# Norm factors as powers on GpSimd, routing cut into pieces, loads and diagonals moved in a layernorm, attention and mixture-of-experts kernel

### Which function is being tuned?

```python
def _layernorm(x, axis=-1, eps=1e-05):
    m = jnp.mean(x, axis=axis, keepdims=True)
    v = jnp.var(x, axis=axis, keepdims=True)
    return (x - m) / jnp.sqrt(v + eps)
...
    xn = _layernorm(x, axis=-1)                      # x: (8, 256, 256)
    # attention part s, on xn
    h = layernorm(xn) * ln_w + ln_b
    Q, K, V = split(h @ W_in + b_in)                 # W_in: 256 x 768
    Q, K = rope_half(Q), rope_half(K)
    A = sum(K / norm(K) * V, over the sequence)
    s = (A[:, None, :] * Q) @ W_out + b_out + xn
    # mixture of experts g, on xn
    probs = softmax(xn @ gate_weight.T)              # 8 experts
    top_v, top_i = top_k(probs, 2); top_v = top_v / sum(top_v)
    y = sum over the two experts of top_v * ((silu(gate) * up) @ down.T)
    #   gate, up = split(xn @ gate_up_proj.T)        # 256 -> 2 x 512, down: 512 -> 256
    return x + s * silu(y)
```

### Which lines change?

The norms' factors are computed by GpSimd as powers of -0.5 (instead of square roots on ScalarE and reciprocals on VectorE), the second routing weight by a power of e, and the router weight and the norm's weight and bias come in one transfer from ScalarE's queue. VectorE's and ScalarE's work in the front stage stands in a new order, and ScalarE copies the logits out of PSUM. The routing is cut into pieces that stand between the first batches' attention work; its rank products go to another bank, and are copied out. The first two row loads stand ahead of a weight load and of its wait; the diagonals are built after the weights of experts 5 and 6. The names `small_in`, `ranks`, `var1`, `var2`, `halves`, `base_e` and `minus1` are new tiles.

```diff
...
 EPS = 1e-5
-WARM = 16
+WARM = 12
 GROUPS = (range(0, 2), range(2, 4), range(4, 8), range(8, 12), range(12, 16))
 NORM_RING = 6
 RW = 2
 CREDIT = 16
+POOL_TILES = 12
 XA_PIECES = 4
 FIRST_GU = 4
 FIRST_PARTS = 6
+DIAGONALS_AFTER = {5: range(0, NT // 2), 6: range(NT // 2, NT)}
 ADD_AFTER = {1: range(0, 4), 2: range(4, 8), 3: range(8, 12), 4: range(12, 16)}
...
             load_piece(0)
-            sp.dma_start(ident, consts[:, C_IDENT:C_IDENT + P]).then_inc(s_ident, 16)
             load_piece(1)
-            sp.dma_start(wgate[:, :, :], w_gate).then_inc(s_wg, 16)
             load_piece(2)
-            sp.dma_start(lnwb[:, 0, :], ln_w).then_inc(s_small, 16)
-            sp.dma_start(lnwb[:, 1, :], ln_b).then_inc(s_small, 16)
-            sp.dma_start(brow, b_in).then_inc(s_small, 16)
             sp.dma_start(win[:, :, :], w_in).then_inc(s_win, 16)
...
             sp.dma_start(st_gu[:, :, :], w_gu[:, 1, :, :]).then_inc(s_stgu1, 16)
+            sp.wait_ge(s_scat, 16 * TOPK * NT)
+            for j in range(2):
+                load(j, j % 2)
             sp.wait_ge(s_first_lo, FIRST_PARTS)
             sp.dma_start(st_dn, w_dn[:, 1, :, :]).then_inc(s_stdn1, 16)
-            sp.wait_ge(s_scat, 16 * TOPK * NT)
-            for j in range(4):
+            for j in range(2, 4):
                 load(j, j % 2)
...
             pool.memset(ones[:, :], 1.0).then_inc(s_ones, 1)
-            pool.memset(eps1[:, :], EPS)
-            pool.memset(eps2[:, :], EPS * EPS)
-            pool.memset(inv_d[:, :], 1.0 / D).then_inc(s_fill, 1)
-            def normalise(n):
-                pool.wait_ge(s_nb, n + 1)
-                for t in GROUPS[n]:
-                    ins = pool.tensor_scalar(xn[:, t, :], xs[:, t, :], mv[:, t, 0:1], rst[:, 1, t:t + 1],
-                                             ALU.subtract, ALU.mult)
-                ins.then_inc(s_xn, 1)
-            for n in range(len(GROUPS) - 1):
-                normalise(n)
+            pool.memset(inv_d[:, :], 1.0 / D)
+            pool.memset(halves[:, :], -0.5)
+            pool.memset(base_e[:, :], math.e)
+            pool.memset(minus1[:, :], -1.0).then_inc(s_fill, 1)
+            pool.wait_ge(s_fill, 1)
+            def factors(n):
+                g = slice(GROUPS[n].start, GROUPS[n].stop)
+                many = g.stop - g.start
+                pool.wait_ge(s_mv, n + 1)
+                link(pool.tensor_scalar(var2[:, g], mv[:, g, 1], 1.0 + EPS, EPS * EPS, ALU.mult, ALU.add))
+                link(pool.tensor_tensor(rst[:, 0, g], var2[:, g], halves[:, 0:1].broadcast_to([P, many]), ALU.pow))
+                link(pool.tensor_tensor(nb0[:, g], mv[:, g, 0], rst[:, 0, g], ALU.mult))
+                pool.tensor_scalar(nb[:, g], nb0[:, g], -1.0, 1.0, ALU.mult, ALU.add).then_inc(s_nb, 1)
+            for n in range(len(GROUPS)):
+                factors(n)
+            link(pool.tensor_scalar(var1[:, :], mv[:, :, 1], EPS, None, ALU.add))
+            link(pool.tensor_tensor(rst[:, 1, :], var1[:, :], halves[:, 0:1].broadcast_to([P, NT]), ALU.pow))
+            link(pool.tensor_tensor(nb1[:, :], mv[:, :, 0], rst[:, 1, :], ALU.mult))
+            pool.tensor_scalar(nb1[:, :], nb1[:, :], -1.0, None, ALU.mult).then_inc(s_nb1, 1)
+            link(pool.tensor_tensor(std2[:, :], var2[:, :], rst[:, 0, :], ALU.mult))
+            pool.tensor_tensor(dev2[:, :], std2[:, :], rst[:, 1, :], ALU.mult).then_inc(s_dev, 1)
+            for t in range(POOL_TILES):
+                pool.tensor_scalar(xn[:, t, :], xs[:, t, :], mv[:, t, 0:1], rst[:, 1, t:t + 1],
+                                   ALU.subtract, ALU.mult).then_inc(s_xn, 1)
             pool.wait_ge(s_slots, 1)
             pool.wait_ge(s_zfill, 16)
             for t in range(NT):
-                if group_of(t) < len(GROUPS) - 1:
-                    pool.wait_ge(s_xn, group_of(t) + 1)
+                if t < POOL_TILES:
+                    pool.wait_ge(s_xn, t + 1)
                 else:
-                    pool.wait_ge(s_xn_act, t - GROUPS[-1].start + 1)
+                    pool.wait_ge(s_xn_act, t - POOL_TILES + 1)
                 for c in range(TOPK):
...
                                ).then_inc(s_xa, 16)
+            def diagonals(tiles):
+                pool.wait_ge(s_wts, 2)
+                for t in tiles:
+                    for c in range(TOPK):
+                        ins = pool.tensor_scalar(diag[:, t, c, :], ident, wts[:, c, t:t + 1], None, ALU.mult)
+                ins.then_inc(s_diag, 1)
+            def weights():
+                m2, larger, ahead, more, ex = (rt[:, n, :] for n in (2, 4, 5, 6, 7))
+                pool.wait_ge(s_ahead, 1)
+                link(pool.tensor_tensor(ex, base_e[:, 0:1].broadcast_to([P, NT]), m2, ALU.pow))
+                link(pool.tensor_scalar(larger, ex, 1.0, None, ALU.add))
+                link(pool.tensor_tensor(larger, larger, minus1[:, 0:1].broadcast_to([P, NT]), ALU.pow))
+                link(pool.tensor_tensor(ex, ex, larger, ALU.mult))
+                link(pool.tensor_tensor(more, larger, ex, ALU.subtract))
+                link(pool.tensor_tensor(more, more, ahead, ALU.mult))
+                pool.tensor_tensor(wts[:, 0, :], ex, more, ALU.add).then_inc(s_wts, 1)
+                pool.tensor_tensor(wts[:, 1, :], larger, more, ALU.subtract).then_inc(s_wts, 1)
             def ended(e):
...
                     add_input(ADD_AFTER[e])
+                if e == 1:
+                    weights()
+                if e in DIAGONALS_AFTER:
+                    diagonals(DIAGONALS_AFTER[e])
                 if e >= E - XA_PIECES:
...
                 pool.sem_inc(s_stored, 1)
...
-            ins.then_inc(s_diag, 1)
             stored(E - 2)
...
                 act.activation(hT_h[:, b, :, :, :], bank[b % 3][:, :], ACT.Copy).then_inc(s_hTh, 1)
-            act.wait_ge(s_fill, 1)
+            act.dma_start(small_in[:, :], small_w).then_inc(s_small, 16)
+            act.dma_start(ident, consts[:, C_IDENT:C_IDENT + P]).then_inc(s_ident, 16)
+            act.dma_start(brow, b_in).then_inc(s_brow, 16)
             act.wait_ge(s_ones, 1)
             act.activation(unused[:, :], ones[:, 0:1], ACT.Sqrt)
-            deviations(0)
+            def logits_out(q):
+                act.wait_ge(s_logit, q + 1)
+                act.activation(lT[:, q, :], bank[5 + q % 2][0:E, :], ACT.Copy).then_inc(s_lT, 1)
             normalise(0); normalise(1)
-            deviations(1)
-            normalise(2); normalise(3)
             act.wait_ge(s_gc, 1)
             act.activation(wg_h[:, :, :], wgc[:, :, :], ACT.Copy).then_inc(s_wgs, 1)
+            normalise(2); normalise(3)
             turned_high(0)
             act.wait_ge(s_lnd, 1)
             act.activation(lnd_b[:, :, :],
                            lnd[:, :].rearrange("p (k a) -> p k a", a=1).broadcast_to([P, KD, P]),
                            ACT.Copy, scale=1.0 / D).then_inc(s_lndb, 1)
-            deviations(2)
+            turned_high(1)
             normalise(4); normalise(5)
-            turned_high(1)
             normalise(6); normalise(7)
-            deviations(3)
             turned_high(2)
             normalise(8); normalise(9)
             turned_high(3)
+            logits_out(0)
             normalise(10); normalise(11)
-            deviations(4)
             turned_high(4)
             normalise(12); normalise(13)
             turned_high(5)
+            act.wait_ge(s_wf, 1)
+            act.activation(win_h[:, :, :], winf[:, :, :], ACT.Copy).then_inc(s_wh, 1)
+            logits_out(1)
             normalise(14); normalise(15)
             turned_high(6)
             turned_high(7)
-            act.wait_ge(s_wf, 1)
-            act.activation(win_h[:, :, :], winf[:, :, :], ACT.Copy).then_inc(s_wh, 1)
+            logits_out(2)
             act.wait_ge(s_wout, 16)
             act.activation(wout_h[:, :, :], wout, ACT.Copy).then_inc(s_oh, 1)
-            act.wait_ge(s_second, 1)
-            act.activation(ex[:, :], rt[:, 2, :], ACT.Exp).then_inc(s_exp, 1)
-            act.activation(unused[:, :], ones[:, 0:1], ACT.Sqrt)
+            logits_out(3)
             def normalise_rows(t):
...
             def gate_sums():
-                pe.wait_ge(s_wg, 16)
+                pe.wait_ge(s_small, 16)
                 for k in range(KD):
                     ins = pe.matmul(bank[7][:, 0:E], ones[:, :], wgate[:, k, :], start=(k == 0), stop=(k == KD - 1))
                 ins.then_inc(s_gsum, 1)
-            def shift(o, lo, hi):
+            def shift(lo, hi, part):
+                o = bank[3][:, 0:D] if lo else bank[4][:, :]
                 pe.wait_ge(s_lndb, 1)
                 pe.wait_ge(s_win, 16)
-                pe.wait_ge(s_small, 16 * 3)
-                for k in range(KD):
-                    pe.matmul(o, lnd_b[:, k, :], win[:, k, lo:hi], start=(k == 0), stop=False)
-                pe.matmul(o, inv_d[:, :], brow[:, lo:hi], start=False, stop=True).then_inc(s_shift, 1)
+                if part < KD:
```

(204 more changed lines are left out.)

47 lines of the change are left out of this document (8 added, 39 removed).

### What does the profiler show before the change?

The page is one execution under the profiler, slowest core; times in us unless marked ns, Lnnn a source line. Parts: engine busy times, 40 slices in busy tenths (PEclk is TensorE's granted clock), DMA queues, the critical chain, the costliest instruction groups (busy, mean ns, idle before and its releaser), DMA issues.

```text
span 328.2 us, 6606 instructions
## 1 busy us (share of the span) xinstructions
PE 301.1 (92%) x1800; PEld 257.9 (79%) x1801; DVE 147.7 (45%) x351; ACT 130.8 (40%) x308; POOL 217.5 (66%) x193
## 2 busy tenths in 40 slices
PE   8797969999948999999999999999999999997864
PEld 8464859889937789888988988988988988986531
DVE  2777967877741333333233243243343333320435
ACT  3765235666524243343334334334334324331211
POOL 2970057777239902994999978809809999777770
PEclk9999999999985999999999999999999999999965
DMA  6999012322522521271271562551552222345474
GB/s 197 367 384 340 9 64 96 110 101 98 176 69 75 196 64 48 58 245 48 60 243 48 176 174 71 178 184 56 182 177 64 71 89 64 111 125 133 130 219 130
DMA packets 27662, 44.57 MB, mean 136 GB/s; under 512 B 3329, under 2 KB 22657, under 8 KB 26626
## 3 DMA queue, kind: packets, MB, share of 16 engines
q1 hardware_dynamic: 22274, 24.49, 22.7%
q0 software_dynamic: 5376, 19.93, 19.4%
HBM read 27.89 MB, written 16.52 MB: 135 GB/s over the span
## 4 chain that ended last, share of the span: by engine, by line
PE 68%; POOL 9%; DVE 9%; issue 6%; ACT 3%; DMA 3%; POOLq 1%; SPq 0%; ACTq 0%
PE bank L798 30%; PE bank L818 14%; PE bank L729 7%; POOL hT L434 4%; PE bank L807 4%; PE bank L760 3%; POOL hT L440 3%; PE bank L769 2%; PE bank L742 2%; POOL xn L427 2%; PE bank L890 2%; DMA hT<-rows,slots_i 1%; PE bank L748 1%; DMA xs<-in_x 1%; DVE bns L904 1%
## 5 line engine op out<-in xcount | busy, mean ns | idle before, releaser
L798 PE MATMUL bank<-gu_h,parts_j 128*128 x312 | 102.6, 411 | 0.0
L798 PEld LDWEIGHTS bank<-gu_h,parts_j 128*128 128x128 f32 x312 | 56.6, 192 | 11.0
L798 PE MATMUL bank<-gu_l,parts_j 128*128 x156 | 62.2, 399 | 0.0
L818 PE MATMUL bank<-dn_h,parts_j 128*128 x312 | 57.3, 280 | 1.6 <-DVE parts_j L1137 1.6
L368 POOL TENSOR_TENSOR gu_h<-st_gu,ones 128x2048 fp32r<-128x2048 f32 x7 | 25.2, 3596 | 50.4 <-PE bank L818 39.5
L1137 DVE TENSOR_TENSOR parts_j<-bank,parts_j 128x512 fp32r<-128x512 f32 x39 | 27.0, 691 | 69.7 <-ACT parts_j L600 69.7
L818 PEld LDWEIGHTS bank<-dn_h,parts_j 128*128 128x128 f32 x312 | 50.7, 188 | 5.3 <-issue 1.8
L357 POOL DMA_INDIRECT rows<-xn,slots_i x32 | 32.1, 1003 | 30.2 <-DVE slots_i L1065 20.8
L1132 DVE TENSOR_TENSOR work_j<-bank,work_j 128x512 f32<-128x512 f32 x39 | 27.0, 691 | 54.1 <-PE bank L798 54.1
L605 ACT ACTIVATE work_j<-bank 128x256 f32<-128x256 f32 x39 | 14.9, 383 | 87.3 <-PE bank L818 87.3
L818 PE MATMUL bank<-dn_l,parts_j 128*128 x156 | 44.2, 283 | 0.0
(11 more groups left out here) (150 smaller groups left out, 490.8 us busy)
## 6 DMA issues: line engine op xcount, KB each, us to landing
st_gu<-in_w_gu POOLq DMA_DIRECT2D x6, 1024.0 KB, 5.2
rows<-parts_j SPq DMA_DIRECT2D x1, 4992.0 KB, 22.0
work_j<-rows SPq DMA_DIRECT2D x39, 128.0 KB, 2.1
rows<-work_j SPq DMA_DIRECT2D x39, 128.0 KB, 1.7
work_j<-in_w_dn POOLq DMA_DIRECT2D x6, 512.0 KB, 4.4
st_gu<-in_w_gu SPq DMA_DIRECT2D x2, 1024.0 KB, 14.7
work_a<-in_x POOLq DMA_DIRECT2D x4, 512.0 KB, 5.0
result<-xs SPq DMA_DIRECT2D x8, 256.0 KB, 2.5
```

The costliest lines, as they stand in the source:

```text
L798: ins = pe.matmul(bank[2 * up + u][:, :], a[:, u, k, :], c, start=(n == 0), stop=(n == 3 * KD - 1))
L818: ins = pe.matmul(bank[6][:, 0:D], a[:, u, c, :], b_, start=(n == 0), stop=(n == 3 * KI - 1))
```

### How long did it take before?

| what | us |
|---|---|
| median of 3 runs | 331.14 (329.2 to 331.18) |
| the profiled execution's own time | 331.03 |
| its span | 328.2 |
| TensorE matmul busy | 301.1 (92%) |
| GpSimd busy | 217.5 (66%) |
| VectorE busy | 147.7 (45%) |
| ScalarE busy | 130.8 (40%) |
| last two jobs' results copied out of PSUM, at | 294.91 and 298.63 |
| first issue of the second gather, at | 299.55 |

### What did the forecast say?

The end is set from the start to the first expert job and in the final gathers, with expert jobs bound by TensorE unchanged: 331.1 - 6.5 - 4 = 320.6 us, range 316 to 325.5.

### Did it help?

The edit saved 5.1% of the run time.

| what | before | after |
|---|---|---|
| median, us (4 executions each) | 331.16 (329.2 to 331.59) | 314.21 (312.95 to 315.88) |
| ratio after to before, 95% interval | | 0.949 (0.943 to 0.956) |
| the profiled execution's own time, us | 331.03 | 315.41 |
| its span, us | 328.2 | 313.6 |
| first expert product starts, us | 102.28 | 95.03 |

The ratios are taken over the executions within 1.5% of each kernel's fastest (two of the six of the kernel with the routing in one piece lie above that), the medians over all.

A forecast was written before the change was run, and what follows sets the result against it.

The forecast's parts named there:

- The term at the end: Final gathers: diagonals moved into GpSimd's pauses after experts 5 and 6 start the first gather earlier; 4 us taken.
- the store in the chain of waits: Before the final gathers: last store the first gather needs lands at 273.1, GpSimd issues at 279.36; 6 us less.
- 2 us in case the second gather had to wait: Final gathers: second gather may wait for expert 7's stores, leaving only some 2 us of gain; 4 us taken.
- The term in front of the experts: Start to first expert job: first two row loads wait only for the scatter and four low parts; 6.5 us gained.
- job 0's rows turned at 93: Before the experts: scatter ends near 87.5, rows land near 89.5, the load's 3.7 us puts job 0 at about 93.
- The reading of the queue's order: Before the experts: job 0's load waited behind two staged weight loads, issued at 95.80; TensorE stood still 5.84 us.
- Slots were put near 46: Routing: starts near 30 but is cut up by other work, so slots come near 46, later than before.
- the scatter's end near 87.5: Scatter before the experts: about 41.5 us long after slots near 46, ending near 87.5.
- TensorE would still stand idle: Before job 0: TensorE probably still idles a few microseconds, waiting for the scatter.
- the load's 3.7 us: Job 0's row load: takes 3.7 us (95.80 to 99.52) after the scatter's rows land, putting job 0 at about 93.
- Routing was to start 3 us earlier: Front stage: with deviations off ScalarE, factors off VectorE and x first, routing starts some 3 us earlier, near 30.
- The way to a slower kernel: Front stage: five groups with GpSimd powers, about 2 us each, delay slots over 10 us; about 334 us, chance 0.03.

### Why the direction was right and the size was not

The prediction said 320.6 us, from 331.1 less 6.5 us in front of the experts and 4 us at the end, in a range of 316 to 325.5. The kernel took 314.21 us, 17 us less than before, 1.8 us below the range. The end's term was too small by 2.9 us, the front's by 0.75, and the clock and the spread of the executions had no term at all.

The main cause of the gain is two waits taken out of the path: the load of job 0's rows no longer stands behind an unrelated weight load in the queue (with that alone the kernel took 326.57 us against 332.2, 5.6 us less), and GpSimd no longer spends 18.6 us on the 32 diagonals between the last expert's weights and the final gather (with that alone 325.65 us, 6.55 us less). Both together gave 317.92 us, 14.3 us less. The powers, fewer transfers and the routing in pieces brought the rest, some 2 to 3 us.

**The term at the end was mis-sized: 4 us forecast, 6.9 in the traces, 6.55 measured alone.** Two steps made it. First, I took the store in the chain of waits (landing at 273.1) for the one that the gather waited for. GpSimd was then inside its diagonals; the store that it needed had come earlier. With the diagonals alone moved away, the gather starts 3.17 us behind the copy of expert 6's last result, and in the kernel before that copy was at 265.87, so the gather was held up from 269.0 to 279.36, 10.3 us and not 6. Second, I took off 2 us in case the second gather had to wait for the stores of expert 7. It waited for nothing: its first issue follows the first gather's last by 1.25 us (280.29, 281.54), as all the others do. The results of the last three jobs come only behind it (282.55 to 290.95), so the rows of expert 7 had been stored. What caps the gain I had not named: the work behind the last job. TensorE's products of the first gather start there and take 7.2 us, and VectorE's 16 closing operations take 10.8 us more (300.25 to 311.04). From the last job's result to the end of the span it is 22.65 us (290.95 to 313.6), against 29.57 before. That is 6.9 us. No issue of a gather is in the chain that ended last any more, so by this trace gathers that end sooner would add nothing; the three last jobs, whose rows the second gather does not read, take the 13.3 us before that last result (277.68 to 290.95).

**The term in front of the experts was near: 6.5 us forecast, 7.25 in the traces.** The sum had job 0's rows turned at 93 instead of 99.52; they were turned at 91.59, 7.9 us earlier, of which 7.25 reach the first expert product. The reading of the queue's order was right. Slots were put near 46 and came at 46.29, the scatter's end near 87.5 and came at 87.2. What missed is that TensorE would still stand idle, waiting for the scatter: the load's 3.7 us (95.80 to 99.52 before) were too much, as the rows were turned 2.24 us behind their load (89.35 to 91.59) with no idle time before them. The end of the attention part on TensorE set that moment, and the first expert product started at 95.03 instead of 102.28. Between the end of the last scatter's span (87.2) and the loads (89.35) lie 2.15 us, near the 2 that I had allowed for the rows to land. The Trainium skill, in Perfetto Trace Analysis, section DMA Instruction — SWDGE (GPSIMD), says that the profiler's end of such an instruction is when the last descriptors are made and not when the data has moved; this trace agrees, by those 2.15 us.

**The clock had no term in the sum.** Behind the idle 5.84 us TensorE's granted clock was 0.54 of full speed, nearly all of it the 1.2 GHz level, from 95 to 105; after the change it is 0.83 in the same ten microseconds, and 1.00 in the profiled execution of the two moves alone. The traces also show it fall behind short waits, in some executions and not in others: behind a wait of 2.68 us it was 0.50 for 5 us with the diagonals alone moved, and behind one of 2.70 us at the same place 1.00 in the kernel before. With the same code the whole change had spans of 311.1 and 311.2 us at a mean clock of 0.994, and of 313.6 and 314.1 us at 0.984 and 0.977. That is some 2.5 us, and the median of 314.21 lies between the two pairs. With the traces' 14.6 us for its 10.5 the sum would have come to 316.5 us, still inside the range. The other 2.4 us are a profiled execution of after that was 1.2 us slower than its median, and 1.0 us by which the profiled execution of before stood further above its own span (2.8 us against 1.8). The first fits the lower clock of that execution; what makes the second was not shown.

**The front stage did what was expected of it, and only part of it arrives.** Routing was to start 3 us earlier and started 2.9 us earlier (33.09 to 30.22). Alone, with both moves undone, it gave 5.1 us in the medians (3.5 to 9), of which the trace shows 1.0 us at the first expert product; beside both moves about 2 us, from ratios of 0.957 (0.948 to 0.966) without it and 0.951 (0.947 to 0.955) with it. The executions with the clock up, taken at different times, agree: spans of 313.9 us without it (mean clock 0.995) and of 311.1 and 311.2 with it (0.994), 2.7 us apart. Putting the routing together again started the scatter at 40.55 instead of 46.29, won nothing by that, and cost about 2.4 us by the ratios (0.958 against 0.951): TensorE then waits 3.06 us at once and the clock stands at 0.51 for about 7 us. How much of the front stage's share is the clock and how much is work is not settled.

**The way to a slower kernel** was five groups of chained operations with a power each on GpSimd, at about 2 us a group, that would delay the slots by over 10 us. The price was near and the delay was not: the groups took 1.5 to 1.85 us from first operation to last, of which the power was 0.70 to 1.01 us, and a sixth power, for all 16 tiles at once, took 2.92 us. Yet the slots came at 46.29, as early as forecast, and the routing started 2.9 us earlier than before: these chains did not hold it up.

### What carries over to other kernels?

When an engine is busy until the moment at which it could first have waited, the chain of waits may name something that landed in that time but was not what it needed, as it did here with the store at 271.39. Find the needed event by its own row (here the copy of the last result of that expert), and add the distance that a later, undisturbed wait shows.

After taking a wait away, work out what sets the end next, from the rows behind the last job, before sizing the gain; here it was TensorE's and VectorE's closing work and not a store. Look, too, at jobs that are there for the worst case only: the last three of the 39 hold no row that the second gather reads and take 13.3 us. And look in each queue for small urgent transfers behind an unrelated wait: moving the first loads by a few lines was worth 5.6 us alone, the whole new front stage 5.1 us alone and about 2 beside the moves.

### What did the runs show of the hardware?

GpSimd's power took longer with each value in a partition: 0.73 us for two values in each partition, 1.00 us for four and 2.92 us for sixteen, where multiplications of the same shapes took 0.19, 0.20 and 0.22 us. From GpSimd's timeline after:

```profile
5.44 0.73 POOL L350 TENSOR_TENSOR rst<-var,halves 128x2 f32<-128x2 f32 x1
6.24 0.19 POOL L351 TENSOR_TENSOR nb<-mv,rst 128x2 f32<-128x2 f32 x1
...
9.84 1.00 POOL L350 TENSOR_TENSOR rst<-var,halves 128x4 f32<-128x4 f32 x1
...
18.19 2.92 POOL L358 TENSOR_TENSOR rst<-var,halves 128x16 f32<-128x16 f32 x1
21.20 0.22 POOL L359 TENSOR_TENSOR nb<-mv,rst 128x16 f32<-128x16 f32 x1
```

The granted clock also falls behind single waits of TensorE of 2 to 3 us, and not each time: behind 2.34 us (up to 48.49) the kernel after ran at a mean of 0.66 from 50 to 55. Behind a wait of 2.68 to 2.70 us at one and the same place of the program, the kernel before and that with both moves kept 1.00 from 45 to 50, that with the loads alone moved had 0.66, and that with the diagonals alone moved 0.50.
